# Another order of steps in a kernel of gated attention, causal attention and experts, and another last batch's end

### Which function is being tuned?

```python
x = _layernorm(x + _L0_attn_ref(x, ...))   # 16 heads of 64; a gate keeps 32 tokens of each batch
x = _layernorm(x + _L0_ffn_ref(x, ...))

def _L0_ffn_ref(x, g1, Wq, Wdkv, Wuk, Wuv, Wo, g2, gate_w, w1, w2):
    x = x + _mla(_rmsnorm(x, g1), Wq, Wdkv, Wuk, Wuv, Wo)   # causal softmax attention, 16 heads of 8
    x = x + _moe(_rmsnorm(x, g2), gate_w, w1, w2)           # 8 experts, the best 2 of each token
    return x

def _moe(h, gate_w, w1, w2):
    t = h.reshape(B * S, D)
    logits = t @ gate_w
    top_v, top_i = jax.lax.top_k(logits, TOP_K)
    gates = jax.nn.softmax(top_v, axis=-1)
    combine = jnp.zeros((T, N_EXP), t.dtype).at[jnp.arange(T)[:, None], top_i].add(gates)
    hid = jax.nn.silu(jnp.einsum('td,edh->teh', t, w1))
    ye = jnp.einsum('teh,ehd->ted', hid, w2)
    return jnp.einsum('te,ted->td', combine, ye).reshape(B, S, D)
```

### Which lines change?

The places of many steps change. The second batch has a table of its own, `OF_SECOND`, which puts its preparation (`next`, `nextT`, `qkv`, `parts`) 6 to 8 slots later than the common table did. The first two batches' `normalize` moves from before the attention to places -1.5 and 8.5, and the buffers `rs1` and `off1` hold four batches for it and not two. Masking (`select`), additions, the later batches' first norms and the unread products get other places too, and there are 30 unread products and not 29.

In the last batch, the last expert's product goes to two banks: chunks 0 and 1 are the step `down`, chunks 2 and 3 a new step `rest`. VectorE takes the statistics of the first two chunks between them. The last root is a `Sqrt` on ScalarE, loaded ahead by one `Sqrt` of a single column after the last `Tanh`, and a reciprocal on VectorE, in place of a power on GpSimd. ScalarE writes one chunk of the result and VectorE three, these by subtract and multiply without the offset. Two tiles in `prob` that are used before the pipeline (`XT`, `WQKV`) swap places.

```diff
@@ -612,36 +612,41 @@
 
 AHEAD = 10
 IN_SLOT = {"weight": 0.05, "score": 0.1, "maximum": 0.25, "unit": 0.95}
-GATE_AT, SUM_AT, ADD_AT = 1.0, 1.01, 2.82
+GATE_AT, SUM_AT, ADD_AT = 1.0, 1.01, 2.32
 
 UNITS = {"usual": (13, 1.0, 3), 6: (13, 1.0, 3), 7: (14.5, 1.0, 4)}
 
-SELECT_AT = (3.0, 4.0, 4.2, 4.21)
+SELECT_AT = (1.8, 4.0, 5.2, 5.51)
 VALUE_AT = (4.0, 6.5, 7.5, 7.5)
-OF_GROUP = {"keys": -12.05, "queries": -13.55, "shift": -4.1, "again": -3.35, "values": -8.0}
+OF_GROUP = {"keys": -12.05, "queries": -13.2, "shift": -4.1, "again": -3.35, "values": -7.65}
 
 OF_BATCH = {
-    ("next", 0): -37.05, ("nextT", 0): -31.5, ("qkv", 0): -29.6, ("parts", 0): -29.59, ("qkv", 1): -29.6,
-    ("parts", 1): -29.29, ("qkv", 2): -27.8, ("parts", 2): -27.74, ("qkv", 3): -26.6, ("parts", 3): -26.59,
-    ("turn", 0): 26.65, ("turn", 1): 27.5, ("turn", 2): 29.05, ("turn", 3): 29.8, ("attnT", 0): 30.6,
-    ("project", 0): 31.25, ("statistics", 0): 31.26, ("moments", 0): 31.9, ("root", 0): 32.11, ("scale", 0): 33.25,
-    ("residuals", 0): 40.51, ("tokensT", 0): 35.9, ("split", 0): 35.61, ("logits", 0): 36.25, ("rank", 0): 36.41,
-    ("compare", 0): 36.85, ("count", 0): 38.8, ("combine", 0): 39.61, ("norm", 0): 64.85, ("norm root", 0): 65.31,
+    ("next", 0): -38.15, ("nextT", 0): -32.15, ("qkv", 0): -29.8, ("parts", 0): -29.59, ("qkv", 1): -28.6,
+    ("parts", 1): -28.59, ("qkv", 2): -27.65, ("parts", 2): -27.44, ("qkv", 3): -26.6, ("parts", 3): -26.39,
+    ("turn", 0): 26.3, ("turn", 1): 27.7, ("turn", 2): 28.75, ("turn", 3): 29.8, ("attnT", 0): 30.55,
+    ("project", 0): 31.25, ("statistics", 0): 31.26, ("moments", 0): 31.7, ("root", 0): 32.41, ("scale", 0): 33.25,
+    ("residuals", 0): 40.26, ("tokensT", 0): 35.05, ("split", 0): 35.81, ("logits", 0): 36.55, ("rank", 0): 36.61,
+    ("compare", 0): 36.7, ("count", 0): 38.85, ("combine", 0): 40.31, ("norm", 0): 64.85, ("norm root", 0): 65.26,
     ("result", 0): 67.1,
 }
 
+OF_SECOND = {
+    ("next", 0): -30.85, ("nextT", 0): -23.15, ("qkv", 0): -21.8, ("parts", 0): -21.59, ("qkv", 1): -20.6,
+    ("parts", 1): -20.59, ("qkv", 2): -19.3, ("parts", 2): -19.64, ("qkv", 3): -18.6, ("parts", 3): -18.39,
+}
+
 OF_LAST = {
-    ("turn", 0): 26.8, ("turn", 1): 28.1, ("turn", 2): 28.6, ("turn", 3): 28.6, ("attnT", 0): 29.9,
+    ("turn", 0): 27.0, ("turn", 1): 28.1, ("turn", 2): 28.6, ("turn", 3): 28.6, ("attnT", 0): 29.9,
     ("project", 0): 31.45, ("statistics", 0): 31.61, ("moments", 0): 31.7, ("root", 0): 32.11, ("scale", 0): 32.25,
-    ("residuals", 0): 32.61, ("tokensT", 0): 35.6, ("split", 0): 35.26, ("logits", 0): 36.9, ("rank", 0): 35.26,
-    ("compare", 0): 36.4, ("count", 0): 38.3, ("combine", 0): 40.46, ("norm", 0): 64.0, ("norm root", 0): 67.61,
-    ("result", 0): 71.1,
+    ("residuals", 0): 30.61, ("tokensT", 0): 35.6, ("split", 0): 35.26, ("logits", 0): 36.9, ("rank", 0): 36.26,
+    ("compare", 0): 36.4, ("count", 0): 39.3, ("combine", 0): 40.46, ("norm", 0): 63.0, ("norm root", 0): 67.61,
+    ("result", 0): 70.1,
 }
 
-NORMAL = {"apply": 0.0, "deviations": 1.0, "variances": 1.8, "first root": 2.01, "offset": 3.0, "normalize": 3.01}
-EARLY = {0: -41.35, 1: -26.1}
-NORMALIZE_EARLY = {0: -8.35, 1: -9.9}
-NORMAL_FROM = {2: -1.3, 3: 16.7, 4: 22.7, 5: 40.7, 6: 67.7, 7: 97.7}
+NORMAL = {"apply": 0.0, "deviations": 1.0, "variances": 1.8, "first root": 1.81, "offset": 3.0, "normalize": 3.01}
+EARLY = {0: -40.35, 1: -25.75}
+NORMALIZE_EARLY = {0: 8.5, 1: -1.5}
+NORMAL_FROM = {2: -0.3, 3: 13.7, 4: 22.7, 5: 39.7, 6: 61.7, 7: 94.7}
 
 OTHER_HALF = {
     ("half parts", 0): -40.25, ("half parts", 1): -40.15, ("half parts", 2): -10.2, ("half parts", 3): -8.2,
...
@@ -651,15 +656,15 @@
 }
 
 UNREAD_AT = [
-    -40.12, -40.11, -32.9, -30.0, -9.2, -7.2, -5.2, -1.2, -0.2, 0.8, 1.8, 2.8, 3.8, 7.8, 8.8, 9.8, 11.8, 13.8, 15.8,
-    17.8, 19.8, 22.8, 24.8, 26.8, 29.8, 31.8, 34.8, 37.8, 187.3
+    -40.12, -40.11, -37.7, -32.9, -30.0, -9.2, -7.2, -5.2, -1.2, -0.2, 0.8, 1.8, 2.8, 3.8, 9.8, 11.8, 13.8, 15.8,
+    17.8, 19.8, 22.8, 24.8, 26.8, 27.8, 29.8, 31.8, 34.8, 37.8, 57.8, 187.3
 ]
 
 OFFSET_EARLY = -8.9
 
 ROWS_FROM, ROWS_PITCH = -11.5, 1.5
 
-IN_TURN = ("apply", "unread", "half parts", "half scores", "half outputs", "half delta", "turn", "attnT", "project", "tokensT", "logits", "again", "keys", "queries", "nextT", "qkv", "hidden",
+IN_TURN = ("rest", "apply", "unread", "half parts", "half scores", "half outputs", "half delta", "turn", "attnT", "project", "tokensT", "logits", "again", "keys", "queries", "nextT", "qkv", "hidden",
            "down")
 BANKS = 3
 
...
@@ -703,8 +708,11 @@
             else:
                 put(slot + pitch * SUM_AT, "sum", b, n)
                 put(slot + pitch * ADD_AT, "add", b, n)
+                if (b, n) == (B - 1, NE - 1):
+                    put(slot + pitch * IN_SLOT["unit"], "rest", b, n)
         for (what, n), at in OF_BATCH.items():
-            put(first + (OF_LAST.get((what, n), at) if b == B - 1 else at), what, b, n)
+            own = OF_LAST if b == B - 1 else OF_SECOND if b == 1 else {}
+            put(first + own.get((what, n), at), what, b, n)
         if b >= ROWS_EARLY:
             put(ROWS_FROM + ROWS_PITCH * (b - ROWS_EARLY), "rows", b, 0)
         for what, at in NORMAL.items():
...
@@ -737,9 +745,10 @@
 
         st1, mv1 = sb("st1", [P, 2, C, 6]), sb("mv1", [P, 2, C, 2])
 
-        ve1, rs1 = sb("ve1", [P, 2, 2, C]), sb("rs1", [P, 2, 2, C])
+        ve1, rs1 = sb("ve1", [P, 2, 2, C]), sb("rs1", [P, 4, 2, C])
         both, spare = sb("both", [P, C]), sb("spare2", [P, C])
-        rv1, off1 = sb("rv1", [P, 2, C]), sb("off1", [P, 2, C])
+        spare3 = sb("spare3", [P, 1])
+        rv1, off1 = sb("rv1", [P, 2, C]), sb("off1", [P, 4, C])
         xr = sb("xr", [P, C, D])
         xrT = sb("xrT", [P, T])
         qT = sb("qT", [P, 2, T], F32R)
...
@@ -844,7 +853,7 @@
                     pool.tensor_tensor(rs1[:, 0, 0, :], ve1[:, 0, 0, :], mhalf[:, 0:C], ALU.pow).then_inc(s["rs1_ready"], 1)
                 elif what == "first root":
                     pool.wait_ge(s["ve1_ready"], b + 1)
-                    pool.tensor_tensor(rs1[:, b % 2, :, :].rearrange("p k c -> p (k c)"),
+                    pool.tensor_tensor(rs1[:, b % 4, :, :].rearrange("p k c -> p (k c)"),
                                        ve1[:, b % 2, :, :].rearrange("p k c -> p (k c)"), mhalf[:, :],
                                        ALU.pow).then_inc(s["rs1_ready"], 1)
                 elif what == "next" and b == 0:
...
@@ -893,7 +902,7 @@
                     wait_free(pool, "down", b, n)
                     pool.tensor_tensor(acc[:, b % 2, :, :], acc[:, b % 2, :, :], prod[:, n % 2, :, :],
                                        ALU.add).then_inc(s["prod_used"], 1)
-                elif what == "norm root":
+                elif what == "norm root" and b < B - 1:
                     pool.wait_ge(s["ve3_ready"], b + 1)
                     pool.tensor_tensor(rs3[:, :], ve3[:, :], mhalf[:, 0:C], ALU.pow).then_inc(s["rs3_ready"], 1)
 
...
@@ -1023,7 +1032,14 @@
                 elif what == "down":
                     for k in range(2):
                         wait_free(pe, "hidden", b, 2 * n + k)
-                    for c in range(C):
+
+                    for c in range(C // 2 if (b, n) == (B - 1, NE - 1) else C):
+                        for k in range(2):
+                            last = mm(into[:, D * c:D * c + D], hid[:, n % 2, k, P * c:P * c + P],
+                                      wexp2[:, n, k, :], start=(k == 0), stop=(k == 1))
+                    last.then_inc(is_full(*step), 1)
+                elif what == "rest":
+                    for c in range(C // 2, C):
                         for k in range(2):
                             last = mm(into[:, D * c:D * c + D], hid[:, n % 2, k, P * c:P * c + P],
                                       wexp2[:, n, k, :], start=(k == 0), stop=(k == 1))
...
@@ -1088,8 +1104,8 @@
                     if b == 0:
                         act.wait_ge(s["xr_first"], C)
                     for c in range(C):
-                        last = A(X[:, C * b + c, :], X[:, C * b + c, :], ACT.Identity, bias=off1[:, b % 2, c:c + 1],
-                                 scale=rs1[:, b % 2, 0, c:c + 1])
+                        last = A(X[:, C * b + c, :], X[:, C * b + c, :], ACT.Identity, bias=off1[:, b % 4, c:c + 1],
+                                 scale=rs1[:, b % 4, 0, c:c + 1])
                     last.then_inc(s["x_ready"], 1)
                 elif what == "half parts":
                     wait_full(act, what, 0, n)
...
@@ -1157,6 +1173,12 @@
                         wait_free(act, "hidden", before // (2 * NE), before % (2 * NE))
                     wait_full(act, "hidden", b, n)
                     A(tanh[:, n % 2, :], bank("hidden", b, n)[:, :], ACT.Tanh, scale=0.5).then_inc(s["tanh_ready"], 1)
+                    if (b, n) == (B - 1, 2 * NE - 1):
+
```

(50 more changed lines are left out.)

### What did one profiled run look like?

One profiled execution on the slowest core, in us unless ns is written; L12 is line 12 of the kernel. 1 busy time (PEld: TensorE's weight loads), 2 busy tenths in 40 slices (PEclk: granted clock), 3 DMA queues, 4 the chain that ended last, 5 costly groups with the idle time before them and its releaser, 6 DMA issues.

```text
span 677.1 us, 14123 instructions
## 1 busy us (share of the span) xinstructions
PE 637.5 (94%) x5047; PEld 421.2 (62%) x5047; DVE 519.7 (77%) x1814; ACT 425.9 (63%) x777; POOL 252.9 (37%) x320
## 2 busy tenths in 40 slices
PE   7999888998899999899999999999999999999895
PEld 3576444454466676666666566766676667756785
DVE  2756688677788889877988798789887987864675
ACT  3663656575767666757685768675867676674442
POOL 8130612222424353335343434343435253443432
PEclk9999899697999999989999899999999999999988
DMA  8600000000000000000000000000000000000000
GB/s 315 196 19 17 0 1 1 2 1 1 1 1 2 1 1 1 17 1 1 2 16 1 1 2 16 1 3 1 17 1 1 1 16 1 1 1 16 1 16 16
DMA packets 10070, 12.15 MB, mean 18 GB/s; under 512 B 1609, under 2 KB 8210, under 8 KB 9746
## 3 DMA queue, kind: packets, MB, share of 16 engines
q1 hardware_dynamic: 9250, 11.25, 5.0%
q10 hardware_dynamic: 752, 0.01, 0.1%
HBM read 9.16 MB, written 2.10 MB: 17 GB/s over the span
## 4 chain that ended last, share of the span: by engine, by line
PE 65%; DVE 11%; ACT 5%; issue 5%; POOL 2%; POOLq 0%; ACTq 0%; DVEq 0%
PE turn L1028 15%; PE turn L1021 12%; PE psV L1072 11%; PE psW L1060 8%; PE turn L983 5%; DVE psS L1283 4%; PE psS L1043 3%; PE turn L973 3%; PE turn L991 2%; ACT prob L1191 2%; PE turn L1002 1%; ACT X L1091 1%; ACT late L1159 1%; DVE late L1342 1%; PE turn L1013 1%
## 5 line engine op out<-in xcount | busy, mean ns | idle before, releaser
L1191 ACT ACTIVATE prob<-psW 128x1024 f32<-128x1024 f32 (+1 forms) x192 | 183.2, 954 | 106.3 <-PE psW L1060 105.7
L1283 DVE CUSTOM_DVE_ANT_0 psS<-psS,maskb 128x512 f32<-128x512 f32 (+2 forms) x498 | 232.1, 518 | 19.3 <-PE psS L1043 18.6
L886 POOL TENSOR_SCALAR_AFFINE_SELECT prob<-prob 128x512 f32<-128x512 f32 x128 | 80.0, 637 | 221.4 <-ACT prob L1191 217.2
L1028 PE MATMUL turn<-wexp,late 128*128 128x128 f32 x1024 | 129.6, 280 | 0.2 <-DVE late L1342 0.2
L1028 PEld LDWEIGHTS turn<-wexp,late 128*128 128x128 f32 x1024 | 120.9, 193 | 10.1 <-issue 7.5
L1342 DVE SCALAR_TENSOR_TENSOR late<-late,turn 128x512 f32<-128x512 f32 x128 | 87.5, 685 | 46.0 <-ACT late L1159 45.0
L1159 ACT ACTIVATE late<-turn 128x512 f32<-128x512 f32 x128 | 76.4, 597 | 46.9 <-PE turn L1021 42.8
L894 POOL TENSOR_TENSOR late<-late 128x512 f32<-128x512 f32 x62 | 79.5, 1282 | 61.7 <-DVE late L1361 61.7
L1060 PE MATMUL psW<-qT,kT 26*128 26x256 f32 (+2 forms) x512 | 94.2, 404 | 8.6 <-ACT prob L1191 8.0
L1043 PE MATMUL psS<-kT,qT 24*128 24x256 f32 (+1 forms) x498 | 92.3, 406 | 4.5 <-DVE top L1283 3.4
L1072 PE MATMUL psV<-prob,va 128*32 128x512 f32 (+3 forms) x1024 | 93.2, 460 | 0.8 <-POOL prob L886 0.8
(11 more groups left out here) (272 smaller groups left out, 883.5 us busy)
## 6 DMA issues: line engine op xcount, KB each, us to landing
prob<-in_xT SPq DMA_DIRECT2D x4, 512.0 KB, 6.4
X<-in_x SPq DMA_DIRECT2D x1, 2048.0 KB, 16.3
out<-late SPq DMA_DIRECT2D x8, 256.0 KB, 2.2
prob<-in_wqkvT SPq DMA_DIRECT2D x1, 1024.0 KB
late<-in_w SPq DMA_DIRECT2D x1, 1024.0 KB, 9.6
prob<-in_wqkvT SPq DMA_DIRECT2D x2, 256.0 KB, 3.5
late<-in_woutT SPq DMA_DIRECT2D x1, 512.0 KB
oT<-base_rows SPq DMA_DIRECT2D x2, 256.0 KB, 3.1
```

Source lines behind the costliest of these rows:

```text
L886: pool.affine_select(out=blk, in_=blk, compare_op=ALU.is_ge, fill=0.0, base=0, pattern=[[0, 4], [1, P]], channel_multiplier=-1).then_inc(s ...
L1028: last = mm(into[:, D * c:D * c + D], hid[:, n % 2, k, P * c:P * c + P], wexp2[:, n, k, :], start=(k == 0), stop=(k == 1))
L1191: A(into, src, ACT.Exp).then_inc(s["exp_ready"], 1)
L1283: last = V.tensor_tensor_reduce(at, at, maskb[:, T - P * (c + 1):T], 1.0, BIG, ALU.add, ALU.max, top[:, u % 2, c, 2 * p + j:2 * p + j + 1])
```

### How fast was the old version?

| what | value |
|---|---|
| median of 3 runs | 679.62 us (675.57 to 682.0) |
| profiled execution, its own time | 679.0 us |
| its span in the trace | 677.1 us |
| PE busy, share of the span | 637.5 us, 94% |
| DVE busy | 519.7 us, 77% |
| ACT busy | 425.9 us, 63% |
| POOL busy | 252.9 us, 37% |
| mean granted TensorE clock | 0.971 |

### What was expected?

The prediction took TensorE to bound the kernel in its middle, with room at the beginning and end. Its sum was 679.6 - 6 (beginning) - 1.5 (end), about 672 us, with a range of 662 to 681 us.

### What happened to the run time?

The kernel now needs 1.1% less time.

The changed kernel takes 673.13 us (median of 22 runs, 667.53 to 679.0) against 680.3 us before (median of 22). A ratio is taken from the runs within 1.5% of their kernel's fastest, 18 of the 22 of the changed kernel, which are called the compared runs here. It is 0.9894, with a 95% interval of 0.987 to 0.9918, so it is about 1.1% faster.

The account below looks back on a forecast made before the run.

Parts of the forecast that it names:

- The beginning: Pipeline from 80 to 180 us: the new places win about a third of 17.8 us, an estimate of 6 us.
- this wait: Before the first batch's attention: preparing the second batch later removes a transpose's 2.0 us wait for GpSimd's scaled rows.
- a third of 17.8 us: From 80 to 180 us: share taken of 7.8 us of TensorE idle time and up to about 10 us of clock.
- The room itself: From 80 to 180 us: 7.8 us of idle time, and up to about 10 us more at clock 1.00, not 0.89.
- The reason given beside it: Just before the first batch's attention: preparing the second batch later takes pressure off VectorE and ScalarE; no separate size.
- The clock: Strongest way to the other side: second batch's first scores wait, one more 40 us window falls to 0.85, costing 6 us.
- the middle: From 180 to 260 us, TensorE busy 77.84 of 80 us: at most 2.2 us to win per stretch, almost none expected.
- The end: Last batch's end: half the sums and statistics earlier, a shorter root, longer VectorE chunks; together about 1.5 us saved.
- Half of the last sums and statistics: Last expert: 1.13 us of accumulations and 0.87 us of statistics move into VectorE's waiting time, 1.0 us in all.
- The root: Last norm: GpSimd's 1.02 us root gives way to root and reciprocal on four columns, taken as about half as long.
- Three chunks on VectorE: Last batch's result: three chunks on VectorE take longer than two; no separate size given.

### Why the time came out as predicted

The forecast was 672 us, and 673.13 us was measured. The sum was right; one of its reasons was not, and its largest term had been sized by a guess that luck made good.

**The main cause is the second batch's preparation, which now runs later.** With only its table and the first two batches' early norm places put back, the changed kernel took 676.34 us, and its mean was 4.8 us above the changed kernel's, 3.5 us of that at equal granted clock (every kernel's mean put at a clock of 0.972 by a line fitted through the compared runs, 4.1 us per 0.01). Which of the two does it was not tried. What they remove is seen in the trace: TensorE stood still for 2.0 us at 74 us, since the second batch's transpose waited for rows that GpSimd scaled, which waited in turn (1.96 us) for ScalarE to normalize that batch's four chunks, and ScalarE had waited 1.95 us for their offset. In the changed kernel GpSimd is done 1.7 us before the transpose. In all eight kernels that were traced the wait is there (2.0 or 3.0 us) where the second batch lacks its table, and gone where it has it; at equal clock the first four stand at 677.5 to 678.7 us and the others at 673.2 to 675.8 us. With the second batch put back the wait is 3.0 us long, beside the 3.5 us that it costs; what the rest is was not isolated.

**The beginning, forecast at 6 us.** That there was room between 80 and 180 us, and that this wait would go, was right. The size was a third of 17.8 us of idle time and slow clock, chosen and not worked out; that it fitted is luck. What came is 3.5 us at equal clock for the second batch, and about 2 us that go with the granted clock (the mean rose from 0.9707 to 0.9757, at 4.1 us per 0.01); why the clock rose was not found. With the end's 1.2 us that makes the 6.7 us between the means, 679.2 and 672.5 us. The room itself was put too high: 0.11 of clock over 100 us, taken as 10 us, is some 6.7 us by the fitted line, an estimate. The reason given beside it, that VectorE and ScalarE would be relieved ahead of the first attention, was wrong: TensorE waited 8.0 us for their exponentials and maxima from 60 to 190 us before the change, and 7.9 us after. In the other traces these waits come to 7.7, 7.8 and 8.9 us without the second batch's table, and to 8.8, 9.3 and 11.8 us with it.

**The clock.** The forecast named a lower granted clock as the way in which the gain could be lost, and put one more window of 40 us at 0.85 at 6 us; by the fitted line that is some 3.6 us, an estimate. A gain lost with a lower clock was seen in one experiment: with the beginning's new tables and the new end, but the old places of all other steps, the mean clock was 0.9648, and the kernel took 677.8 us with no gain that can be measured, although at equal clock it was 2.9 us below the kernel before. So the second batch's table pays in full only together with the first two batches' other new places: with both, and the places of batches 2 to 7 put back (but for the first root of their norms), the mean clock was 0.9750. Which of those places does it, and why the clock follows them, stays open; single ones were not tried. Putting the list of unread products back left it at 0.9742, so it isn't that list alone.

**No gain in the middle.** TensorE was busy for 77.84 of 80 us there before, and the forecast gave the later batches' places almost nothing. With those of batches 2 to 7 put back the kernel took 671.57 us, no more than with them.

**The end, forecast at 1.5 us,** came to 1.21 us in the trace, and to 9.80 to 9.82 us from the last Tanh to the end of the span in every kernel that has it, against 11.03 us before. Its terms were off in opposite ways. Half of the last sums and statistics, said to save up to 1.0 us, saved 0.49 us: VectorE had been idle for only 0.66 us before the last sums, so two sums got ahead of the last product's end, and the first half's statistics began 0.13 us behind it. The root, said to take about half of 1.02 us, saved 0.76 us, since an addition of 0.17 us ahead of it went too, and root and reciprocal took 0.30 + 0.18 us. Three chunks on VectorE took 0.85 us and two had taken 0.60 us, longer as forecast, but the store was issued 0.08 us sooner after the offset, since ScalarE's two (0.88 us) had been the longer part and its one took 0.49 us; from the issue to the end it then took 0.12 us longer. With the end alone the kernel took 678.2 us (ratio 0.9981, interval 0.9947 to 1.0016), which cannot be told from no change.

The root on ScalarE needs another table there, and its load is kept off the path: it began at 666.18 us and took 1.28 us, and the root followed at 671.15 us. The Trainium skill, "ScalarE: Activation LUTs", section "What ACT_TABLE_LOAD costs", gives about 1283 ns for such a load and about 1380 ns for a drain beside it. The trace agrees on the load and shows no such drain, as only 0.02 us lie between the last Tanh and the load, and 0.02 us between the load and the next instruction. Nothing waited for it here.

### What carries over to other kernels?

Where one engine bounds a software pipeline, look for the single wait at its beginning that a chain across two slower engines causes, and move that chain's consumer later, so that the wait falls on an engine with time to spare. Judge such a change by many runs and beside their granted clock, as one part of it may be cancelled by the clock until the others are there. A last norm is shortened by taking the statistics of half of it early only as far as its engine was idle.

### What did the runs show of the hardware that was not expected?

The time of one and the same kernel follows its mean granted clock closely: the changed kernel took 677.31 us at 0.964 and 667.53 us at 0.984. A clock lower by 0.01 in a span of 675 us is 13.5 us at 1.2 and not 2.4 GHz, and costs 4.1 us by a line fitted through 128 runs of the kernel before, the changed one and its six variants, so a microsecond at the lower level cost about 0.3 us. The Trainium skill, "TensorE: Matmul & The Clock Gate", section "Terms", gives the penalty as the throttled time times one less the clock's share, which at half clock would be 0.5; the runs here show less, in a kernel whose TensorE also waits for other engines.

The clock also fell where TensorE had hardly been idle. In the changed kernel's windows of 10 us it was busy for 9.37 us from 100 to 110 us, with many short products, and the clock stood at half through the next window:

```profile
100.00:110.00 10.00, 9.37 (x192) 4.78 (x192) 7.71 (x29) 8.16 (x18) 2.74 (x5) 0.93 0.01 2
110.00:120.00 10.00, 9.67 (x47) 5.00 (x45) 8.90 (x32) 6.48 (x11) 2.42 (x3) 0.50 0.01 2
```

The kernel before had the same stretch of short products (198 products, busy for 9.44 us from 100 to 110 us), and its next window stood at 0.94, so the short products alone do not settle it. Nor does the kernel alone: from 40 to 50 us the changed kernel's trace has TensorE busy for 9.91 of 10 us at a clock of 0.65, and the trace with the places of batches 2 to 7 put back has it busy for 9.91 us at 1.00. What brings the clock down here stays open.
